# Closing stretch of a two-layer graph kernel: elu, variance, the order of three queues, per-tile counting and two stores

**Profiler page.** One profiled execution on the slowest core, in us unless ns is written; L12 is line 12 of the kernel. 1 busy time (PEld: TensorE's weight loads), 2 busy tenths in 40 slices (PEclk: granted clock), 3 DMA queues, 4 the chain that ended last, 5 costly groups with the idle time before them and its releaser, 6 DMA issues. The chain is left out here.

```text
span 253.3 us, 4876 instructions; the slowest of 8 cores (252.5 to 253.3 us)
## 1 busy us (share of the span) xinstructions
PE 232.3 (92%) x1575; PEld 158.4 (63%) x1575; DVE 196.7 (78%) x622; ACT 153.3 (61%) x266; POOL 124.5 (49%) x180
## 2 busy tenths in 40 slices
PE   1979779999999998999998999999999989898895
PEld 1646447787777776777777744444545433796694
DVE  1988999888989899998977449889389667647643
ACT  2455676567676775868666775644646737762451
POOL 2799999766566899566001431463654160301100
PEclk9999999999999999999999999999999999999999
DMA  5895665464441434680000000000000000000000
GB/s 157 244 291 172 232 203 176 166 250 170 164 148 53 177 126 166 219 282 1 3 0 0 4 0 0 0 3 1 4 0 0 1 3 0 1 3 0 0 3 21
DMA packets 6814, 21.79 MB, mean 86 GB/s; under 512 B 1499, under 2 KB 4230, under 8 KB 4486
## 3 DMA queue, kind: packets, MB, share of 16 engines
q1 hardware_dynamic: 6640, 21.29, 24.8%
q10 hardware_dynamic: 150, 0.20, 0.3%
HBM read 21.35 MB, written 0.13 MB: 85 GB/s over the span
## 5 line engine op out<-in xcount | busy, mean ns | idle before, releaser
L462 POOL TENSOR_SCALAR mask_slot<-slotA 128x256 bf16<-128x256 int32 x56 | 64.5, 1152 | 21.2 <-DVE mx L508 18.1
L549 ACT ACTIVATE pT<-bank 128x512 f16<-128x512 f32 x64 | 38.0, 598 | 30.3 <-PE bank L531 30.0
L571 PE MATMUL bank<-pT,v 128*128 128x256 f16 x384 | 51.4, 273 | 0.0
L544 DVE TENSOR_TENSOR pT<-bank,pT 128x512 f16<-128x512 f32 x64 | 42.8, 685 | 9.0 <-ACT pT L549 8.1
L487 PE MATMUL bank<-xT,tT 128*128 128x512 f16 x192 | 44.1, 379 | 0.5 <-DVE tT L400 0.5
L531 PE MATMUL bank<-ident,z 128*128 128x128 f32 x256 | 38.4, 274 | 4.5 <-DVE pT L544 3.7
L571 PEld LDWEIGHTS bank<-pT,v 128*128 128x128 f16 x384 | 37.4, 98 | 3.8
L531 PEld LDWEIGHTS bank<-ident,z 128*128 128x128 f32 x256 | 29.7, 141 | 10.5 <-issue 5.7
L508 DVE CUSTOM_DVE_ANT_0 z<-bank,mask_slot 128x512 f32<-128x512 f32 x56 | 35.2, 683 | 0.6
L846 PE MATMUL bank<-hid_ring,w2a 128*128 128x512 f32 x64 | 33.7, 610 | 0.8 <-DVE hid_ring L836 0.6
L822 ACT ACTIVATE hid_ring<-bank,b1a 128x512 f32<-128x512 f32 x32 | 21.9, 688 | 17.5 <-PE bank L815 17.1
(11 more groups left out here) (220 smaller groups left out, 362.2 us busy)
## 6 DMA issues: line engine op xcount, KB each, us to landing
slotA<-in_adj SPq DMA_DIRECT2D x16, 1024.0 KB, 6.3
x<-in_x SPq DMA_DIRECT2D x4, 256.0 KB, 5.5
w1b_raw<-in_w1b SPq DMA_DIRECT2D x1, 1024.0 KB, 10.2
w2b<-in_w2b SPq DMA_DIRECT2D x1, 1024.0 KB, 12.1
raw<-in_w1a SPq DMA_DIRECT2D x1, 512.0 KB, 8.1
w2a<-in_w2a SPq DMA_DIRECT2D x1, 512.0 KB, 7.1
raw<-in_wqkv ACTq DMA_DIRECT2D x1, 192.0 KB, 4.6
out<-x SPq DMA_DIRECT2D x1, 128.0 KB, 1.9
```

Source lines behind the costliest of these rows:

```text
L462: return eng.tensor_scalar(mask_of(n)[:, cols], adj_slot[:, n % ADJ_RING, cols], 0.0, MASKED, ALU.is_le, ALU.mult)
L544: eng.tensor_tensor(pT16[:, u // 2, keys, 1, rows], src, pT16[:, u // 2, keys, 0, rows], ALU.subtract).then_inc(A.s[f"spilled{q % 2}"], 1)
L549: eng.activation(pT16[:, u // 2, keys, 0, rows], src, ACT.Copy).then_inc(A.s["spilled_hi"], 1)
L571: mm = pe.matmul(bank[6 + w][:, 0:PAIR * P], v16[:, j, s, :], pT16[:, w, j, t, :], start=j == 0 and n == 0, stop=j == TILES - 1 and n == 2)
```

**Old kernel.**

| what | us |
|---|---|
| time, median of 3 runs | 255.32 |
| time of the profiled execution | 255.13 |
| its span on the slowest core | 253.3 |
| spans of the eight cores | 252.5 to 253.3 |
| TensorE busy | 232.3 (92%) |
| VectorE (DVE) busy | 196.7 (78%) |
| ScalarE (ACT) busy | 153.3 (61%) |
| GpSimd (POOL) busy | 124.5 (49%) |
| DVE adds the bias of the last experts (L797), start and length | 249.19, 0.42 |
| store of x, 128 KB, from issue to landing | 1.9 |

**Computes.**

```python
def _L1_gnn_ref(h, adj, W, a):
    Wh = h @ W
    Wh1 = Wh @ a[:d_out]
    Wh2 = Wh @ a[d_out:]
    e = Wh1 + Wh2.T
    e = jnp.where(e > 0, e, ALPHA * e)
    scores = jnp.where(adj > 0, e, NEG_FILL)
    attention = jax.nn.softmax(scores, axis=1)
    return jax.nn.elu(attention @ Wh)

x = x + _L0_gnn_ref(_layernorm(x), adj, ...)   # attention over all 2048 nodes
x = x + _L0_ffn_ref(_layernorm(x)[None], ...)[0]   # 8 experts of 128, top 2
x = x + _L1_gnn_ref(_layernorm(x), adj, L1_gnn_W, L1_gnn_a)
x = x + _L1_ffn_ref(_layernorm(x)[None], ...)[0]   # 8 experts of 256, relu, top 2
```

**Modification.** Elu was computed as max(a, 0) + (exp(min(a, 0)) - 1) and is now max(a, 0) + min(exp(a), 1), with 1 taken from x ahead of time (own_lower_dve). The front part's scaling goes from DVE to ACT. Statistics are taken per tile right after its x is ready, and var + eps is computed on DVE. In the queue of TensorE the b product of the last group goes up, two transposes go ahead of the product Wh, and 20 fillers replace 18. The bias of the last experts goes one expert up. The last two experts are counted per tile, the second tile in banks of its own, and each tile is stored by itself, the first from SyncE's queue, the second from ACT's.

```diff
@@ -1308,8 +1308,9 @@
 
         own = {k: sem(f"own_{k}") for k in (
             "masked", "part_max", "max_negated", "combine_step", "scales_done", "front_in", "exp_done", "turned", "spilled_dve", "spilled_act",
-            "out_ready", "normed", "neg_done", "neg_exp", "added", "x_done", "hidden", "fired", "mixed_in",
+            "out_ready", "normed", "lowered", "neg_exp", "added", "x_done", "hidden", "fired", "mixed_in",
             "weighed_in", "dotted", "b_col")}
+        stored = sem("stored")
         OWN_W = OWN * P
         OWN_OUT_BANKS = 3
         OWN_BIAS_BANK = 6
@@ -1519,31 +1520,53 @@
                 mm.then_inc(own["out_ready"], 1)
 
 
-        def own_front_dve(dve, u):
-            held(dve, (own["out_ready"], u + 1), (own["combine_step"], 6))
-            dve.tensor_scalar(att[:, u, :], bank[OUT_BANKS[0][u]][:, 0:D], part_weight[:, 0, u:u + 1], None, ALU.mult)\
+        def own_front_act(act, u):
+            held(act, (own["out_ready"], u + 1), (own["combine_step"], 6))
+            act.activation(att[:, u, :], bank[OUT_BANKS[0][u]][:, 0:D], ACT.Identity, scale=part_weight[:, 0, u:u + 1])\
                .then_inc(own["front_in"], 1)
 
 
+        def own_lower_dve(dve):
+            held(dve, (out_added, LAST + 2))
+            dve.tensor_scalar(x[:, 0:OWN, :], x[:, 0:OWN, :], -1.0, None, ALU.add).then_inc(own["lowered"], 1)
+
+
         def own_elu_start_dve(dve, u):
-            held(dve, (own["out_ready"], OWN + u + 1), (own["front_in"], u + 1))
+            held(dve, (own["out_ready"], OWN + u + 1), (own["front_in"], u + 1), (own["combine_step"], 6))
             dve.scalar_tensor_tensor(att[:, u, :], bank[OUT_BANKS[1][u]][:, 0:D], part_weight[:, 1, u:u + 1], att[:, u, :],
                                      ALU.mult, ALU.add).then_inc(own["normed"], 1)
-            held(dve, (own["normed"], u + 1))
-            dve.tensor_scalar(att_neg[:, u, :], att[:, u, :], 0.0, None, ALU.min).then_inc(own["neg_done"], 1)
+            held(dve, (own["normed"], u + 1), (own["lowered"], 1))
             dve.scalar_tensor_tensor(x[:, u, :], att[:, u, :], 0.0, x[:, u, :], ALU.max, ALU.add)\
                .then_inc(own["added"], 1)
 
 
         def own_elu_act(act, u):
-            held(act, (own["neg_done"], u + 1))
-            act.activation(att_neg[:, u, :], att_neg[:, u, :], ACT.Exp).then_inc(own["neg_exp"], 1)
+            held(act, (own["normed"], u + 1))
+            act.activation(att_neg[:, u, :], att[:, u, :], ACT.Exp).then_inc(own["neg_exp"], 1)
 
 
         def own_elu_end_dve(dve, u):
             held(dve, (own["neg_exp"], u + 1), (own["added"], u + 1))
-            dve.scalar_tensor_tensor(x[:, u, :], att_neg[:, u, :], -1.0, x[:, u, :], ALU.add, ALU.add)\
+            dve.scalar_tensor_tensor(x[:, u, :], att_neg[:, u, :], 1.0, x[:, u, :], ALU.min, ALU.add)\
                .then_inc(own["x_done"], 1)
+
+
+        def own_stats_dve(dve, u):
+            held(dve, (own["x_done"], u + 1), (pre.aggregated, GROUP * I1))
+            dve.bn_stats(pre.stats[:, u, :], x[:, u, :]).then_inc(pre.stats_done, 1)
+
+
+        def own_var_dve(dve):
+            held(dve, (pre.stats_done, GROUP * I1 + OWN), (pre.centred, GROUP * I1), (pre.rstd_done, I1))
+            for u in range(OWN):
+                dve.bn_aggr(pre.mv[:, u, :], pre.stats[:, u, :]).then_inc(pre.aggregated, 1)
+            held(dve, (pre.aggregated, GROUP * I1 + OWN))
+            dve.tensor_scalar(pre.var[:, 0:OWN], pre.mv[:, 0:OWN, 1], EPS, None, ALU.add).then_inc(pre.var_done, 1)
+
+
+        def own_rstd_gp(gp):
+            held(gp, (pre.var_done, I1 + 1), (pre.centred, GROUP * I1))
+            gp.tensor_tensor(pre.rstd[:, 0:OWN], pre.var[:, 0:OWN], minus_half[:, 0:OWN], ALU.pow).then_inc(pre.rstd_done, 1)
 
         own_hid = [pT[:, 1, r, :] for r in range(16)]
 
@@ -1567,22 +1590,29 @@
                                bias=b1b[:, m:m + 1], scale=1.0 / WSCALE).then_inc(own["fired"], 1)
 
 
+        LAST_OUT_BANKS = {EXPERTS - 2: 2, EXPERTS - 1: PRE_BANK}
+
+
+        def own_out_bank(e, u):
+            return LAST_OUT_BANKS[e] if e in LAST_OUT_BANKS and u == OWN - 1 else 3 + e % OWN_OUT_BANKS
+
+
         def own_mix_pe(pe, e):
-            b = 3 + e % OWN_OUT_BANKS
             held(pe, (own["fired"], 2 * (e + 1)), (own["weighed_in"], OWN * (e + 1 - OWN_OUT_BANKS)))
             for u in range(OWN):
                 for k in range(2):
                     m = 2 * e + k
-                    mm = pe.matmul(bank[b][:, u * P:(u + 1) * P], own_hid[m][:, u * P:(u + 1) * P],
+                    mm = pe.matmul(bank[own_out_bank(e, u)][:, u * P:(u + 1) * P], own_hid[m][:, u * P:(u + 1) * P],
                                    w2b[:, m * D:(m + 1) * D], start=k == 0, stop=k == 1)
-            mm.then_inc(own["mixed_in"], 1)
+                if e in LAST_OUT_BANKS or u == OWN - 1:
+                    mm.then_inc(own["mixed_in"], 1)
 
 
         def own_add_dve(dve, e):
-            held(dve, (own["mixed_in"], e + 1), (own["weighed_in"], OWN * e),
-                 *(((gates_kept, 1),) if e == 0 else ()))
+            held(dve, (own["weighed_in"], OWN * e), *(((gates_kept, 1),) if e == 0 else ()))
             for u in range(OWN):
-                dve.scalar_tensor_tensor(x[:, u, :], bank[3 + e % OWN_OUT_BANKS][:, u * P:(u + 1) * P],
+                held(dve, (own["mixed_in"], e + 1 + max(e - EXPERTS + 2, 0) + (u if e in LAST_OUT_BANKS else 0)))
+                dve.scalar_tensor_tensor(x[:, u, :], bank[own_out_bank(e, u)][:, u * P:(u + 1) * P],
                                          gates[:, u, e:e + 1], x[:, u, :], ALU.mult, ALU.add)\
                    .then_inc(own["weighed_in"], 1)
 
@@ -1621,10 +1651,9 @@
                     sp.dma_start(w2a[:, :, :], a["w2a"]).then_inc(w2a_loaded, 16)
             sp.dma_start(w1b_raw[:, :], a["w1b"]).then_inc(w1b_loaded, 16)
             sp.dma_start(w2b[:, :], a["w2b"]).then_inc(w2b_loaded, 16)
-            sp.wait_ge(own["weighed_in"], OWN * EXPERTS)
-            stored = sem("stored")
-            sp.dma_start(out.rearrange("(u p) d -> p u d", p=P), x[:, 0:OWN, :]).then_inc(stored, 16)
-            sp.wait_ge(stored, 16)
+            sp.wait_ge(own["weighed_in"], OWN * EXPERTS - 1)
+            sp.dma_start(out[0:P, :], x[:, 0, :]).then_inc(stored, 16)
+            sp.wait_ge(stored, OWN * 16)
 
 
         @block.gpsimd
@@ -1683,7 +1712,7 @@
             last_rstd_gp(gp)
             norm_neg_gp(gp, post, GROUPS + LAST, LAST)
             last_centre_gp(gp)
-            norm_rstd(gp, pre, I1, tiles=OWN)
+            own_rstd_gp(gp)
             gate_exp_gp(gp, I1, tiles=OWN)
 
 
@@ -1708,22 +1737,28 @@
                 experts_act(act, g)
             for u in range(OWN):
                 own_exp_act(act, 0, u)
-            for c in (0, 1, 2, 3, 4):
+            for c in (0, 1, 2):
                 own_spill(act, "act", c)
             b_act(act, LAST, 1.0)
+            own_spill(act, "act", 3)
+            own_spill(act, "act", 4)
             norm_hi(act, post, GROUPS + LAST, LAST, LAST_XN_BANK)
             for u in range(OWN):
                 own_exp_act(act, 1, u)
             own_scale_act(act)
+            own_spill(act, "act", 7)
             wh_act(act, LAST)
-            own_spill(act, "act", 7)
+            for u in range(OWN):
+                own_front_act(act, u)
             for u in range(OWN):
                 own_elu_act(act, u)
             norm_hi(act, pre, I1, 0, PRE_BANK, tiles=OWN)
             for e in range(EXPERTS):
                 own_fire_act(act, e)
-                if e == 5:
+                if e == 4:
                     bias2_act(act, OWN_BIAS_BANK, OWN)
+            act.wait_ge(own["weighed_in"], OWN * EXPERTS)
+            act.dma_start(out[P:2 * P, :], x[:, 1, :]).then_inc(stored, 16)
 
 
         @block.tensor
@@ -1745,21 +1780,23 @@
                 last_turn_pe(pe, h)
             for c in (0, 1, 2):
                 own_turn_pe(pe, c)
-            own_values_pe(pe, 0, 0, FRONT[0:2])
+            own_values_pe(pe, 0, 0, FRONT[0:1])
+            last_b_pe(pe)
+            own_values_pe(pe, 0, 0, FRONT[1:2])
             own_turn_pe(pe, 3)
             own_turn_pe(pe, 4)
+            last_norm_turn_pe(pe)
             own_values_pe(pe, 0, 0, FRONT[2:3])
-            last_b_pe(pe)
             own_turn_pe(pe, 5)
-            last_norm_turn_pe(pe)
-            own_values_pe(pe, 0, 1)
+            own_values_pe(pe, 0, 1, FRONT[0:1])
+            own_turn_pe(pe, 6)
+            own_turn_pe(pe, 7)
             wh_pe(pe, LAST)
-            for c in range(6, 8):
-                own_turn_pe(pe, c)
+            own_values_pe(pe, 0, 1, FRONT[1:3])
             for u in range(OWN):
                 own_values_pe(pe, 1, u)
             pe.wait_ge(terms_made, 6)
-            hold_clock_pe(pe, TURN_BANKS[0], 18)
+            hold_clock_pe(pe, TURN_BANKS[0], 20)
             norm_turn(pe, pre, I1, PRE_BANK, (own["normed"], OWN), tiles=OWN)
```

(10 more changed lines are left out.)

**Outcome.** The kernel now needs 0.62% less time.

The changed kernel takes 253.78 us (median of 4 runs, 253.67 to 254.17) against 255.32 us before; the ratio is 0.9938, 95% interval 0.9927 to 0.9950, so it is faster by 0.6%, about 1.54 us (1.3 to 1.9 us by the interval). A fourth run of the kernel before, 280.23 us, fell in a slower state of the chip and is left out. The profiled execution took 253.87 us with a span of 252.1 us on its slowest core (251.3 to 252.1 us over the eight).

The account below looks back on a forecast made before the run. TensorE was taken to bound the kernel nearly everywhere the change acts, so reordering wins only its gaps. Terms 0.4 + 0.2 + 0.35 + 0.2 = 1.15 us take 255.32 to 254.2 us, 8 times in 10 between 253.7 and 254.9.

Parts of the forecast that it names:

- TensorE's term: TensorE's queue before the centring: removing the 0.44 us wait of the last value products for a spill ends them about 0.4 us earlier.
- Early maxima: Front part, last chunk: maxima come about 3 us earlier because its b product goes ahead of three blocks of value products.
- the strongest way to slower: Last chunk's transposes: if the maxima come no earlier, TensorE idles up to 1.8 us and the time is 256.4 us.
- The dependent chain: Steps without TensorE, from about 231.1 to the centring at 234.44 us: shortens by about 0.2 us.
- The minimum: Second tile's elu in the chain: without the minimum it loses 0.14 us.
- the POOL hop: Variance's epsilon in the chain: on DVE it takes about 0.2 us, against 0.31 us with the hop to POOL.
- Tile by tile statistics: Statistics in the chain: give some 0.1 us back, since the second must wait for its own end step.
- The front scaling: Front part: was not in the chain, since DVE had time for it before 231.1 us.
- The tail: After the last expert products: DVE's last addition should end 0.35 us after them, counted per tile with earlier bias; 0.35 us won.
- The store: End of the kernel: stored in two halves, the last should land about 0.2 us sooner than the one store's 1.9 us.
- Clock and fillers: Before the centring: fillers go from 18 to 20, 0.17 us each, still end before it, so the clock should stay.

**Why the prediction was right, and which term was mis-sized.**

The measured 253.78 us lies in the forecast range of 253.7 to 254.9 us, near its low end, and the direction was right. The forecast was 1.15 us less, 254.2 us; 1.54 us came.

**The main cause** is the wait at the head of TensorE's queue that the new order removed: the last value products waited there for the last turned exponentials, which DVE had still to copy. From the first exponential of the front part to the end of the value products a core needed 16.22 us before and 15.51 us after, 0.71 us less and nearly half of the whole. With the queues' old order alone put back, the stretch took 16.22 us again and the kernel 254.33 us.

**TensorE's term was the most mis-sized one.** The prediction took 0.44 us, the idle time in front of the last value products' matmul row, and so forecast 0.4 us; it was 0.71 us. The weight load of the same products had stood still for 0.65 us. The profile models the ends of matmuls, and with the old order the eight transposes in front ended 0.24 us later by their matmul row than by their weight loads, so the idle time behind them looks too short on the matmul row. A kernel with three waits bears it out: with the last transposes ahead of Wh (the product that makes the last rows of v) but the b product (which the last scores need) late, the weight loads waited 0.32, 0.29 and 0.86 us, together 1.47 us, and the products ended 1.47 us later than in the changed kernel, while the matmul rows' idle time comes to 1.14 us (0.13 + 0.32 + 0.69). The Trainium skill, page "Perfetto Trace Analysis", section "Identifying the Most-Contended Engine", says that matmul busy time is a poor measure of how close a kernel is to its roofline (the peak that it could reach), because pipelined matmuls look smaller in a trace, and names the busy share of the weight loads as one of two better ones. It speaks of busy time. For idle time this case bears out the choice of row, 0.44 us on the one, 0.65 us on the other and 0.71 us lost, but not the direction: the matmuls look longer here, 1.04 us for the eight transposes against 0.86 us for their weight loads.

**Early maxima** were forecast about 3 us earlier. The negated maxima began 223.46 - 215.25 = 8.21 us behind the first exponential, where it was 226.00 - 214.86 = 11.14 us before: 2.9 us. The prediction named their failure to come early as the strongest way to slower, and that hazard was real. With the b product left late and the last transposes moved ahead of Wh, the kernel took 255.18 us, most of the change's gain gone. The price named for it was 1.8 us of idle TensorE at the transposes. In that kernel they waited 0.32 + 0.29 = 0.61 us, and the other 0.86 us of its 1.47 us were the wait of the last value products for the copy of Wh; but it kept three blocks of products ahead of the transposes, so the case that was priced, with one block, was not run. The other half alone, the b product early with Wh ahead of the transposes, lost 0.70 us of the stretch (254.51 us), for TensorE then waited for the tile that Wh multiplies. Of the four orders run, only the one with both halves leaves no wait.

**The dependent chain** from the joining step to the centring was forecast to shorten by about 0.2 us and did so by 0.26 us, 3.32 to 3.06 us. The forecast's own parts make less, 0.14 + 0.1 - 0.1 = 0.14 us. The minimum and the POOL hop were priced at 0.14 and 0.1 us and are worth 0.32 us together, by two kernels that differ in them alone (3.12 and 2.80 us): the hop 0.11 us, as priced, the minimum 0.20 us. It was priced by the room that it took on DVE; what it held up was the exponential on ACT, which started 0.64 us behind the joining step with it and 0.39 us without. Tile by tile statistics were to give 0.1 us back. Against the old order, in which the first statistics waited for both tiles, the loss is some 0.06 us (0.32 - 0.26), an estimate that takes the parts to add up. Against both ends and then both statistics, each waiting for its own tile, it is 0.26 us: with that order alone the stretch took 2.80 us and the kernel 253.48 us. With minimum and hop put back as well in that order, the stretch took 3.12 us, 0.06 us more than in the changed kernel, and the kernel 253.73 us. Times so close do not settle this; the stretches do.

**The front scaling**, moved from DVE to ACT, was put down as worth nothing, since it was not in the chain. With it on ACT and only the queues' order old, the products ended and the second tile's joining began at the same distance as before, 16.22 and 16.26 us. That holds.

**The tail** was forecast at 0.35 us and gave 0.36 us: the last addition ends 0.39 us behind the last expert product instead of 0.75. With per-expert counting and the late bias put back the lag was 0.75 us again and the kernel took 254.20 us. Which of the two did it was not tried.

**The store** was forecast to land 0.2 us sooner than the 1.9 us of the whole one. It landed after 1.6 us, 0.3 us sooner. From the last issue to the end of the span it is 2.0 us in seven kernels with two halves, against 2.2 us with one store. Whether the half size or the second queue did that was not tried. The Trainium skill, page "DMA: Bandwidth & Descriptors", section "Anatomy of one DMA — SWDGE (gpsimd) path", gives a DMA a fixed part of about 2.0 us, mostly the receipt of its last write. The stores here were issued from other queues than those of that section; landing took 1.9 us for 128 KB and 1.6 us for 64 KB. With half the bytes most of the time was left, which agrees with a large fixed part though not with one of 2.0 us.

**Clock and fillers**: TensorE's granted clock stayed full (1.00, 2.4 GHz) over the expert loop, and the loop from the centring to the last product took 15.79 us before and after. The fillers ended at 230.59 + 3.41 = 234.00 us, ahead of the turned tiles at 234.52. What 18 fillers (matmuls whose result nobody reads) would have done in place of 20 was not tried.

**What to carry to other kernels.**

Where TensorE's queue is full, look for the instruction that stands at its head waiting, and size the wait by the idle time of the weight loads, not of the matmuls: here it came within 0.06 us of what was lost in each of the three orders that had a wait. Moving a producer up and moving its consumer up can each be worthless or harmful alone; follow the whole loop over the engines (product, bias, scores, maxima, exponential, transpose, spill) before judging one move. In a chain of short dependent steps over two tiles, where B needs A of the same tile, the order A, A, B, B with each step waiting for its own tile alone was faster than A, B, A, B, here by 0.26 us of 3.06.

**What the runs showed that was not expected.**

The stretches repeat within 0.03 us from core to core and from kernel to kernel: centring to last product was 15.78 to 15.80 us on all cores read, in all eight kernels. The differences between medians of the device time strayed from the stretches by up to 0.2 us (0.55 us where a stretch grew by 0.71, 0.42 us where one grew by 0.36). So a change of a few tenths of a microsecond is read better from a stretch, counted from a mark on the same core, than from the time.

The kernel with the transposes ahead of Wh and the late b product showed that two of TensorE's waits can leave no bracket on the matmul row: one was 0.13 us there, the other lay inside one merged row (1.36 us for eight, where eight took 1.04 us without a wait). The weight loads' rows had both, as 0.32 and 0.29 us.

A weight load's bracket can name the wrong releaser. With the old order of the queues it named the copy of Wh, which had ended 0.66 us earlier; the matmul row beside it named the spill that did end last.
